# Causal mask as contraction rows of the score product, and an earlier transfer of the maxima

## What was changed

The stacks get 26 more rows. Rows of Q and of K behind the maxima are filled so that their product over the 26 rows is a large negative number where the key lies after the query inside a 128 by 128 block, and negligible elsewhere. The scores of the diagonal blocks contract over all 125 rows (the maxima's rows of Q must be zero at that time), the others over 96. The two mask products of a head go, and two of the products are split at the block border. GpSimd makes the marks, one DMA moves them to rows 96 to 124, and ScalarE spreads them over all heads of both pairs of stacks at the end of step -2, which also writes the ones of K and zeros in Q. From step 0 on a small DMA ahead of each half's stack loads sets the maxima's rows of Q back to zero. In all steps but the last the second half of the maxima is sent at the start of the step, which in step 6 is ahead of the loads of the expert weights `w13`. In step 7 VectorE splits the maxima ahead of the slots table.

```diff
+FIVE = 5
+MARKS = -(-128 // FIVE)
+MROWS = XROWS + MARKS
+QUERY_MARKS = [2.0 ** (72 - 26 * i) for i in range(FIVE)]
+KEY_MARKS = [-2.0 ** (26 * i - 52) for i in range(FIVE)]
...
-            Qs.append(sbe(f"Qs{p}", [XROWS, H, TP], BF16))
-            Ks.append(sbe(f"Ks{p}", [XROWS, H, TP], BF16))
+            Qs.append(sbe(f"Qs{p}", [MROWS, H, TP], BF16))
+            Ks.append(sbe(f"Ks{p}", [MROWS, H, TP], BF16))
...
             def step(s, p, F, M, X, R):          # sync engine
+                if X and s < B - 1:
+                    send_maxima(s, 1)
                 if s == B - 2:
...                                               # w13 loads
-                if X:
                     send_maxima(s, 1)            # now only in step B - 1
...
+                        if X:
+                            sp.dma_start(Qs[p][SROWS:XROWS, half * HH:(half + 1) * HH, :],
+                                         padding[0:PARTS, 0:TP // 2].bitcast(BF16).unsqueeze(1).to_broadcast([PARTS, HH, TP])
+                                         ).then_inc(stack_in[half], 16)
...
+            sp.wait_ge(marks_made, 2 * FIVE + 4)
+            sp.dma_start(marks[SROWS:MROWS], marks[0:PARTS + MARKS]).then_inc(marks_in, 16)
...
                 def maxima_scores(m, h):
...
+                    if h == 0 and m < 2:
+                        pe.wait_ge(marks_ready, 2 * (m + 1))
-                    pe.matmul(mx[:, 0, 256:T], ident_bf[:], mask_bf[:, 0, 0:T - 256], start=True, stop=False, skip_group_check=True)
-                    pe.matmul(mx[:, 0, 0:T], q[0:SROWS, h, 256:TP], k[0:SROWS, h, 0:T], start=False, stop=True,
-                              skip_group_check=True).then_inc(mxa_ready, 1)
+                    pe.matmul(mx[:, 0, 0:256], q[0:SROWS, h, 256:TP], k[0:SROWS, h, 0:256], start=True, stop=True)
+                    pe.matmul(mx[:, 0, 256:T], q[:, h, 256:TP], k[:, h, 256:T], start=True, stop=True).then_inc(mxa_ready, 1)
                     wait(pe, mxb_done, H * m + h)
-                    pe.matmul(mx[:, 1, :].rearrange("p (a c) -> p a c", a=2)[:, :, 0:128], ident_bf[:], mask_bf[:], start=True, stop=False, skip_group_check=True)
-                    pe.matmul(mx[:, 1, 0:128], q[0:SROWS, h, 0:128], k[0:SROWS, h, 0:128], start=False, stop=False, skip_group_check=True)
-                    pe.matmul(mx[:, 1, 128:384], q[0:SROWS, h, 128:256], k[0:SROWS, h, 0:256], start=False, stop=True,
-                              skip_group_check=True).then_inc(mxb_ready, 1)
+                    pe.matmul(mx[:, 1, 0:128], q[:, h, 0:128], k[:, h, 0:128], start=True, stop=True)
+                    pe.matmul(mx[:, 1, 128:256], q[0:SROWS, h, 128:256], k[0:SROWS, h, 0:128], start=True, stop=True)
+                    pe.matmul(mx[:, 1, 256:384], q[:, h, 128:256], k[:, h, 128:256], start=True, stop=True).then_inc(mxb_ready, 1)
...
                 if F and not M:                  # ScalarE, start of step -2
-                    act.wait_ge(route_const, 3)
-                    act.wait_ge(pads_ready, 3)
-                    for stack in Ks:
-                        for i in range(SROWS, XROWS):
-                            act.dma_start(stack[i:i + 1, :, :].rearrange("p h (c n) -> p (h c) n", n=128),
-                                          ones_bf[0:H * NT, :]).then_inc(ones_in, 16)
...
                     values(2)                    # ScalarE, end of a step
+                if F and not M:
+                    act.wait_ge(marks_in, 16)
+                    for b in range(2):
+                        for i, stack in enumerate((Qs[b], Ks[b])):
+                            nc.scalar.activation(stack[SROWS:MROWS].rearrange("p h (c n) -> p (h c) n", n=128),
+                                                 marks[SROWS:MROWS, i, :].unsqueeze(1).to_broadcast([PARTS + MARKS, H * NT, 128]),
+                                                 ACT.Copy).then_inc(marks_ready, 1)
...
                     if X and h == 0:             # VectorE: moved ahead of slots_table
                         split_maxima(s, 1)
...
+            query_marks, key_marks = marks[0:PARTS + MARKS, 0, :], marks[0:PARTS + MARKS, 1, :]   # GpSimd, at the start
+            nc.gpsimd.memset(query_marks, QUERY_MARKS[0]).then_inc(marks_made, 1)
+            nc.gpsimd.memset(key_marks, 0.0).then_inc(marks_made, 1)
...                                               # 12 affine_selects of 29x128 bf16
```

More of the change, by code:

```diff
@@ L29 @@
 XROWS = SROWS + PARTS
+FIVE = 5
+MARKS = -(-128 // FIVE)
+MROWS = XROWS + MARKS
+assert MROWS <= 128
+QUERY_MARKS = [2.0 ** (72 - 26 * i) for i in range(FIVE)]
+KEY_MARKS = [-2.0 ** (26 * i - 52) for i in range(FIVE)]
 E, HID, TOPK = 16, 128, 4
@@ L62 @@
 EPS = 1e-5
-NEG = -1.0e30
 ROUTE_OPS = 13
@@ L159, in build @@
         ident_bf = sb("ident_bf", [128, 128], BF16)
-        mask_bf = sb("mask_bf", [128, 2, 128], BF16)
+        marks = sb("marks", [128, 2, 128], BF16)
         iota_e = sb("iota_e", [128, E])
@@ L272, in build @@
         const_in, vec_in, pool_const, prep = sem("const_in"), sem("vec_in"), sem("pool_const"), sem("prep")
-        v_const, fold_ready, bias_ready, convw_in, pads_ready, var_in, deviation_ready, scale_ready, ones_in = sem("v_const"), sem("fold_ready"), sem("bias_ready"), sem("convw_in"), sem("pads_ready"), sem("var_in"), sem("deviation_ready"), sem("scale_ready"), sem("ones_in")
+        v_const, fold_ready, bias_ready, convw_in, pads_ready, var_in, deviation_ready, scale_ready = sem("v_const"), sem("fold_ready"), sem("bias_ready"), sem("convw_in"), sem("pads_ready"), sem("var_in"), sem("deviation_ready"), sem("scale_ready")
+        marks_made, marks_in, marks_ready = sem("marks_made"), sem("marks_in"), sem("marks_ready")
         dve_const, x_in = sem("dve_const"), sem("x_in")
@@ L324, in out_parts, with stacked @@
             return sum(16 * (2 if ROWS[m % NT] % 16 else 1) for m in range(n % SUMMED, n, SUMMED))
+        def stacked(b):
+            return 16 * (LOADS * (b + 1) + max(0, b - 1))
         def plan(s, name, k):
@@ L430, in step @@
                         wait_apart(sp, parts_ready, 4 * f + 2 * half + 2)
-                        wait_apart(sp, stack_in[half], 16 * LOADS * f)
+                        wait_apart(sp, stack_in[half], stacked(f - 1))
                         sp.dma_start(qk_scratch[half].rearrange("q a p t -> p q a t"),
@@ L513, in _ @@
             pe.wait_ge(convw_in, 16)
-            pe.wait_ge(pool_const, 4)
+            pe.wait_ge(pool_const, 2)
             pe.wait_ge(deviation_ready, 1)
@@ L579, in maxima_scores @@
                     if h % HH == 0:
-                        pe.wait_ge(stack_in[h // HH], 16 * LOADS * (m + 1))
+                        pe.wait_ge(stack_in[h // HH], stacked(m))
+                    if h == 0 and m < 2:
+                        pe.wait_ge(marks_ready, 2 * (m + 1))
                     q, k = Qs[m % 2], Ks[m % 2]
                     wait(pe, mxa_done, H * m + h)
-                    pe.matmul(mx[:, 0, 256:T], ident_bf[:], mask_bf[:, 0, 0:T - 256], start=True, stop=False, skip_group_check=True)
-                    pe.matmul(mx[:, 0, 0:T], q[0:SROWS, h, 256:TP], k[0:SROWS, h, 0:T], start=False, stop=True,
-                              skip_group_check=True).then_inc(mxa_ready, 1)
+                    pe.matmul(mx[:, 0, 0:256], q[0:SROWS, h, 256:TP], k[0:SROWS, h, 0:256], start=True, stop=True)
+                    pe.matmul(mx[:, 0, 256:T], q[:, h, 256:TP], k[:, h, 256:T], start=True, stop=True).then_inc(mxa_ready, 1)
                     wait(pe, mxb_done, H * m + h)
-                    pe.matmul(mx[:, 1, :].rearrange("p (a c) -> p a c", a=2)[:, :, 0:128], ident_bf[:], mask_bf[:], start=True, stop=False, skip_group_check=True)
-                    pe.matmul(mx[:, 1, 0:128], q[0:SROWS, h, 0:128], k[0:SROWS, h, 0:128], start=False, stop=False, skip_group_check=True)
-                    pe.matmul(mx[:, 1, 128:384], q[0:SROWS, h, 128:256], k[0:SROWS, h, 0:256], start=False, stop=True,
-                              skip_group_check=True).then_inc(mxb_ready, 1)
+                    pe.matmul(mx[:, 1, 0:128], q[:, h, 0:128], k[:, h, 0:128], start=True, stop=True)
+                    pe.matmul(mx[:, 1, 128:256], q[0:SROWS, h, 128:256], k[0:SROWS, h, 0:128], start=True, stop=True)
+                    pe.matmul(mx[:, 1, 256:384], q[:, h, 128:256], k[:, h, 128:256], start=True, stop=True).then_inc(mxb_ready, 1)
                 def exp_scores(h):
@@ L594, in exp_scores @@
                         pe.wait_ge(nmax_in[h // HH], 16 * PARTS * (s + 1))
-                    if h == 0:
-                        pe.wait_ge(ones_in, 16 * 2 * PARTS)
                     q, k = Qs[p], Ks[p]
                     wait(pe, exp_done, H * s + h)
-                    pe.matmul(ex[:, 0, 0:T], k[:, h, 0:128], q[:, h, 0:T], start=True, stop=True)
-                    pe.matmul(ex[:, 1, 0:T - 128], k[:, h, 128:256], q[:, h, 128:T], start=True, stop=True)
```

(43 more changed lines are left out.)

## What the kernel has to compute

```python
h = gamma * (relu(windows(x) @ W + b) - mean) * rsqrt(var + eps) + beta     # [8, 371, 256]
qkv = layernorm(h) @ attn_W + attn_b
scores = k . q / 4, where key <= query, else -10000                         # per head
h = h + softmax(scores over keys) @ v @ out_W + out_b
n = layernorm(h)
h = h + sum over top 4 of 16 experts(n) * weight + shared_expert(n)
```

## Where the time went without the edit

| what | value |
|---|---|
| median of the runs | 735.5 us |
| profiled execution, its own time | 734.25 us |
| its span | 732.5 us |
| TensorE busy | 602.1 us (82%) |
| VectorE busy | 512.1 us (70%) |
| GpSimd busy | 413.4 us (56%) |
| ScalarE busy | 275.2 us (38%) |
| one steady step, from the convolution at 225.83 to the next at 275.57 | 49.74 us |
| ScalarE `P<-ex`, 128x742 (L899), mean | 786 ns |
| ScalarE `silu<-ex`, 128x128 (L1031), mean | 277 ns |
| ScalarE `qkp<-r`, 371 columns to bf16 (L923), at the start | 0.50 to 0.52 us |
| granted TensorE clock, as a share of full, 20 to 40, 40 to 60, 60 to 80 us | 0.84, 0.61, 0.91 |
| the same, 80 to 360 us, in each stretch of 40 us | 1.00 |

### One profiled run, no edit

One profiled execution on the slowest core, in us unless ns is written; L12 is line 12 of the kernel. 1 busy time (PEld: TensorE's weight loads), 2 busy tenths in 40 slices (PEclk: granted clock), 3 DMA queues, 4 the chain that ended last, 5 costly groups with the idle time before them and its releaser, 6 DMA issues.

```text
span 732.5 us, 14242 instructions
## 1 busy us (share of the span) xinstructions
PE 602.1 (82%) x4020; PEld 434.1 (59%) x4020; DVE 512.1 (70%) x1844; ACT 275.2 (38%) x601; POOL 413.4 (56%) x643
## 2 busy tenths in 40 slices
PE   5967998999889889989884779988999999999000
PEld 4634655756556547566552457667788888888000
DVE  3455776776857867868674545587877888888495
ACT  2302364453443534534542245434334344433000
POOL 5321453545947838759564356536676565566375
PEclk9867999999999999999997989999999999999555
DMA  5364407527265283381594323325596555552695
GB/s 162 83 133 91 106 19 163 160 72 171 62 144 125 64 176 96 100 183 45 125 273 163 93 91 91 117 74 170 173 287 177 163 155 148 162 163 71 247 411 195
DMA packets 65500, 104.50 MB, mean 143 GB/s; under 512 B 13544, under 2 KB 52407, under 8 KB 65041
## 3 DMA queue, kind: packets, MB, share of 16 engines
q1 hardware_dynamic: 48673, 73.96, 38.1%
q0 software_dynamic: 11840, 24.98, 10.0%
q10 hardware_dynamic: 4912, 4.65, 2.1%
HBM read 60.21 MB, written 44.95 MB: 144 GB/s over the span
## 4 chain that ended last, share of the span: by engine, by line
PE 47%; DVE 15%; POOL 12%; issue 5%; DMA 4%; ACT 2%; SPq 1%; POOLq 0%; DVEq 0%
PE ex L830 13%; PE pv L844 7%; PE pv L613 4%; PE work L816 4%; POOL total L1608 3%; PE mx L830 3%; PE work L649 3%; POOL expert_rows L1510 2%; DMA Qs<-nmT 2%; PE work L629 2%; DVE nmax L1157 2%; PE mx L838 2%; POOL rstd L1543 1%; PE ex L599 1%; DVE nmax L1160 1%
## 5 line engine op out<-in xcount | busy, mean ns | idle before, releaser
L1594 POOL DMA_INDIRECT results<-scaled,place_i x108 | 105.4, 976 | 66.5 <-issue 51.5
L899 ACT ACTIVATE P<-ex 128x742 f32<-128x742 f32 x128 | 100.7, 786 | 52.2 <-PE ex L601 51.8
L1510 POOL DMA_INDIRECT expert_rows<-n,row_i x96 | 101.9, 1061 | 20.5 <-issue 20.2
L830 PE MATMUL ex<-w,rowsT 128*128 (+1 forms) x432 | 111.7, 381 | 1.7 <-ACT rowsT L1021 1.1
L1521 POOL TENSOR_SCALAR_AFFINE_SELECT P<-P 128x256 f32<-128x256 f32 x128 | 52.4, 410 | 74.6 <-ACT P L899 73.7
L1157 DVE TENSOR_REDUCE nmax<-mx 128x1 f32<-128x371 f32 x128 | 68.8, 537 | 29.2 <-PE mx L584 28.9
L844 PE MATMUL pv<-w,hiddenT 128*128 (+1 forms) x264 | 79.1, 382 | 0.2 <-DVE scaled L1403 0.2
L830 PEld LDWEIGHTS ex<-w,rowsT 128*128 128x128 f32 x432 | 73.7, 190 | 8.3 <-issue 2.6
L1021 ACT ACTIVATE rowsT<-work 128x256 f32<-128x256 f32 x132 | 50.6, 383 | 62.0 <-PE work L816 60.9
L1364 DVE COPY hiddenT<-mx 128x128 f32<-128x128 f32 x132 | 38.4, 291 | 46.1 <-PE mx L838 45.8
L1543 POOL TENSOR_TENSOR rstd<-mv,neg_half 128x1 f32<-128x1 f32 (+1 forms) x48 | 27.9, 581 | 60.2 <-DVE mv L1231 58.5
(11 more groups left out here) (207 smaller groups left out, 1310.7 us busy)
## 6 DMA issues: line engine op xcount, KB each, us to landing
rows<-expert_rows SPq DMA_DIRECT2D x108, 134.5 KB
yc<-results SPq DMA_DIRECT2D x24, 512.0 KB, 10.9
qk_scratch<-qkp SPq DMA_DIRECT2D x16, 576.0 KB, 3.6
Qs<-qk_scratch SPq DMA_DIRECT2D x96, 96.0 KB, 3.1
w<-w_in SPq DMA_DIRECT2D x3, 2176.0 KB, 12.1
Ks<-qk_scratch SPq DMA_DIRECT2D x16, 288.0 KB, 4.8
Ks<-qk_scratch SPq DMA_DIRECT2D x16, 192.0 KB, 5.3
expert_rows<-n SPq DMA_DIRECT2D x24, 128.0 KB
```

The source lines that it names most:

```text
L830: mm = pe.matmul(hid_place(j), rowsT[:, j % 2, 128 * c:128 * (c + 1)], w13[:, c, bass.ds(expert[n], 1), :].rearrange("p a h -> p (a h)") i ...
L899: nc.scalar.activation(P[:, h % 8, :, :], ex[:, :, 0:T], ACT.Exp).then_inc(exp_done, 1)
L1510: nc.gpsimd.indirect_dma_start(out=expert_rows, out_offset=bass.IndirectOffsetOnAxis(ap=row_i[0:ROWS[t], n:n + 1], axis=0), in_=n2[0:ROWS[ ...
L1594: nc.gpsimd.indirect_dma_start(out=results, out_offset=bass.IndirectOffsetOnAxis(ap=place_i[:, u:u + 1], axis=0), in_=scaled[:, u, :], in_ ...
```

## A guess before measuring

It took a chain of waits from TensorE's convolution through GpSimd's masks and sends to VectorE's maxima as the bound. 735.5 - 6 (mask products) - 8 (step 6 wait) + 2 (start copies) = 723.5 us, between 715 and 731.

## On the chip

Faster: a run takes 1.2% less time than it did.

The change takes 725.83 us (median of four runs, 725.04 to 727.89) where the kernel before takes 735.15 (four runs, one more than above): a ratio of 0.988, with a 95% interval of 0.985 to 0.992. The forecast was 723.5, between 715 and 731. The profiled execution took 726.28 us, its span is 724.5.

What follows compares the result with a forecast made beforehand.

Steps and rivals of the forecast that it cites:

- The wait of step 6 would go, worth 8 us: Step 6 scores: the 9.18 us wait for maxima goes, GpSimd holds some 2.5 of it; 7 + 1 us back.
- Taking away the two mask products of every head would give 6 us over the batches: Steady batches: 5 heads of 16 gain from the removed products, 0.8 us a batch, about 6 us over seven batches.
- Copies on ScalarE would cost 2 us at the start: Start: four copies, an estimated 5.3 us each; an idle stretch up to 49.87 takes most, 2 us remain as delay.
- The strongest counter-case: Start: ScalarE's copies take 34 us in all, hold first normalised rows some 16 us, time 738 us; chance of slower 0.06.

## Looking back

### Why the prediction was right in its time, and where its sum was wrong

The main cause of the gain is the earlier transfer of the maxima. With that part of the change alone the kernel took 722.42 us, 12.6 less than before; with the mask part alone (contraction rows in place of the mask products, the maxima again behind the expert weights) it took 737.03, 2.0 more. The 9.3 us of the change are the first with some of it given back by the second.

The forecast of 723.5 us came within 2.3 us of the measured 725.83, in part by luck. Of the three terms of its sum the largest held, one gave nothing, and 2.5 us that no term has came in other stretches of the profiled execution.

- **The wait of step 6 would go, worth 8 us.** TensorE stood still there for 9.18 us until maxima landed that were queued behind expert weights. This step of the sum held in the change: from one output projection to the next, step 6 took 42.77 us for 50.84. But its parts were mis-sized and cancelled. The prediction took 2.5 us off for GpSimd's masks and sends, with no row that gives this figure, and added 1 us for the half clock behind the wait. With the earlier transfer alone step 6 became 10.98 us shorter: the wait of 9.18 us, and 1.70 of two groups of value products that had run at half clock. GpSimd lies on the chain of the step then, but TensorE waited for it 0.41 us and not 2.5. In the change, two groups of value products of that step ran again at half clock (2.48 and 2.66 us for 1.44), which is 2.3 of the 2.9 us by which its step 6 is longer than with the transfer alone.
- **Taking away the two mask products of every head would give 6 us over the batches: wrong.** It gave nothing: five steps took 244.02 us for 243.69. That the products are mostly off the path was right: at full clock a steady step took 49.1 us for 49.76, 0.65 less where they are worth 2.5 of TensorE's time and the prediction had 0.8 a batch. In one execution without them, whose five steps lost nothing to the clock, the five took 239.87 us, 3.8 less. What the prediction left out is that TensorE, without these products, loses its clock more often. Of four kernels without them, three had two of the five steps lengthened by 1.1 to 2.6 us against that execution, up to 51.7 us; in the five kernels with mask products, or with others in their place, the clock lengthened none. With identity products (identity times identity into the same columns, which the scores then overwrite) in the place of the mask products the clock stayed at 1.00 through all five steps, the steady ones took 49.7 us, and the kernel took 726.37, the same as without. The mean granted clock tells it over all runs: 0.912 to 0.930 in the four kernels without these products (the change: 0.917 to 0.926), 0.931 to 0.943 in the three with identity products. The mask products do not rule a fall out: with the earlier transfer alone the clock fell once, right behind the five steps. Why it falls in a given step stays open; TensorE's longest wait in the five steps was 0.9 us with and without these products.
- **Copies on ScalarE would cost 2 us at the start.** Each of the four takes 5.3 us, as estimated. By the prediction's own figures, 21 us behind 31.94 end 3 us behind 49.87, and not 2; the first normalised rows did come 3.1 us later behind the first convolution of batch 1 (21.59 us for 18.51). The stretch from that convolution to the one of batch 2 grew by 2.2 us in the change and by 3.0 with the identity products, but with the mask part alone, which has the same copies and the same delay, it took 50.04 us for 50.12. TensorE's clock differed behind the delay, from 55 to 60 us: 0.76 with the mask part alone, 0.50 in the other two. Moving two of the four copies to VectorE brought the stretch down to 49.60 us, below before. It did not bring the time down: 727.33 us, at the same ratio to before as the change. So the delay is shown, and what it costs in the time is not.
- **The strongest counter-case**, copies of 8.5 us each that hold the start some 16 us, did not come: they took 5.3.

Open is how the 3 to 4 us between the transfer alone and the change divide between start, step 6 and clock. With identity products in place and two copies moved to VectorE, where neither the start nor the five steps lose much, the kernel still took 726.33 us. Of the 4.6 us between the spans of its profiled execution and that of the transfer alone, 3.6 lie in step 6 (43.50 us for 39.86) and 2.4 ahead of the first convolution of batch 1, a stretch of 29.5 to 31.9 us in the executions of the nine kernels; other stretches are shorter. Ten products of a convolution at full clock took 2.38 us in every kernel with the contraction rows and 2.32 in the two without; why is open too.

### What to carry to other kernels

Look first for a transfer that stands in a queue behind a large load nobody needs yet; here a reordering of a few lines gave the whole gain. Work taken off an engine with waits from others in every step is worth only what of it is on the chain, here 0.65 of 2.5 us in a step, and on TensorE not even that is safe: look at the granted clock after the cut as well as at the busy time. When a change has two parts, time each alone.

### What the runs showed of the hardware

- Three transfers of 5.8 KB, issued right behind two of 2.2 MB on the sync engine's queue, landed 16.8 us after the last of them was issued, and TensorE waited 9.18 us for them. Issued ahead of the two, they did not hold TensorE up in the change, and held it up by 1.10 us in the kernel with two copies moved to VectorE.
- The granted clock of this kernel answers to small cuts. TensorE was busy for about 90% of a steady stretch of 40 us without the two mask products of a head and with identity products in their place (35.1 to 36.7 us against 35.4 to 37.1), and yet between 200 and 360 us the clock was 0.91 to 1.00 without them and 1.00 with them.
- A GpSimd copy of 29x6144 bf16 (5.30 us) held up a VectorE instruction that needs 0.40 us otherwise: begun 0.34 us after the copy, it took 5.11 us. The Trainium skill, in "SBUF — State Buffer", section "SBUF: two separate sides", says that GpSimd shares a pair of ports with certain VectorE instructions as an exclusive lock, and that the one that comes second waits for the whole instruction of the first. The trace agrees, with the copy ending at 53.35 us and the instruction at 53.50, and a reduction of VectorE that began beside the copy taking its 0.41 us.
- The same copy takes 5.30 us on ScalarE, 5.30 on GpSimd and 2.32 on VectorE.
